# First attention: a chunk's positions are found directly behind its ranks, and sends move one pass ahead

**Trace summary.** One profiled execution on the slowest core, in us unless ns is written; L12 is line 12 of the kernel. 1 busy time (PEld: TensorE's weight loads), 2 busy tenths in 40 slices (PEclk: granted clock), 3 DMA queues, 4 the chain that ended last, 5 costly groups with the idle time before them and its releaser, 6 DMA issues. The chain is left out here.

```text
span 984.3 us, 28493 instructions
## 1 busy us (share of the span) xinstructions
PE 802.7 (82%) x9490; PEld 667.4 (68%) x9490; DVE 637.1 (65%) x2166; ACT 578.2 (59%) x1371; POOL 518.3 (53%) x645
## 2 busy tenths in 40 slices
PE   2799999999998514999995377887859989869997
PEld 1577777777776414999995255555537878759996
DVE  5688888888879451444464489998954566325554
ACT  2698899889887202666654277777756641113332
POOL 5012166566574763444445777777200745717777
PEclk9999999999999556999998599999988999969999
DMA  6011122122124622444333233333122213244441
GB/s 222 23 35 33 30 63 61 56 62 61 56 70 145 200 84 78 134 134 131 133 114 98 59 82 79 80 83 81 40 75 82 103 65 129 105 132 146 136 125 53
DMA packets 73720, 90.58 MB, mean 92 GB/s; under 512 B 24048, under 2 KB 56181, under 8 KB 73104
## 3 DMA queue, kind: packets, MB, share of 16 engines
q1 hardware_dynamic: 53872, 48.91, 16.9%
q0 software_dynamic: 17152, 39.36, 12.1%
q10 hardware_dynamic: 2592, 0.95, 0.4%
HBM read 50.47 MB, written 35.01 MB: 87 GB/s over the span
## 5 line engine op out<-in xcount | busy, mean ns | idle before, releaser
L1182 POOL DMA_INDIRECT f_rows_in<-f_xn_all,f_pos_i x128 | 125.1, 977 | 48.3 <-issue 37.2
L785 POOL DMA_INDIRECT a_got<-f_rows_out,f_pos_i x128 | 122.8, 959 | 41.5 <-issue 35.4
L1580 POOL DMA_INDIRECT out<-f1e_y,f1e_ids x72 | 76.4, 1062 | 43.5 <-DVE f1e_y L1639 26.9
L1182 POOL DMA_INDIRECT f_rows_in<-f1r_xn_all,f_pos_i x64 | 61.5, 961 | 67.1 <-DVEq L1249 30.7
L1588 POOL DMA_DIRECT2D f_rows_out<-f0e_y x80 | 44.0, 549 | 88.2 <-DVE f0e_y L1642 70.6
L394 DVE TENSOR_REDUCE a_mx<-a_ps_s 128x16 f32<-128x1024 f32 x64 | 77.7, 1214 | 14.6 <-PE a_ps_s L613 14.5
L1692 ACT ACTIVATE f0e_hT<-f0e_ps_h,f0e_w 128x256 f32<-128x256 f32 (+1 forms) x160 | 63.8, 450 | 38.7 <-PE f0e_ps_h L1722 38.7
L628 PE MATMUL a_ps_t<-ident,a_pr 128*128 128x128 f32 x512 | 72.0, 285 | 15.8 <-ACT a_xnT L562 12.2
L1642 DVE TENSOR_TENSOR f0e_y<-f0e_ps_y,f0e_w 128x256 f32<-128x256 f32 (+1 forms) x80 | 31.7, 397 | 81.0 <-PE f0e_ps_y L1732 80.0
L533 ACT ACTIVATE a_prT<-a_ps_t 128x512 f32<-128x512 f32 x128 | 69.5, 595 | 24.7 <-PE a_ps_t L628 24.7
L628 PEld LDWEIGHTS a_ps_t<-ident,a_pr 128*128 128x128 f32 x512 | 57.0, 144 | 35.5 <-ACT a_pr L526 20.1
(11 more groups left out here) (301 smaller groups left out, 1998.9 us busy)
## 6 DMA issues: line engine op xcount, KB each, us to landing
f1e_x<-f_rows_in SPq DMA_DIRECT2D x32, 272.0 KB, 2.8
f0e_x<-f_rows_in SPq DMA_DIRECT2D x64, 128.0 KB, 2.0
f_rows_out<-f0e_y POOLq DMA_DIRECT2D x64, 128.0 KB, 2.0
f_w<-in_f_w SPq DMA_DIRECT2D x16, 257.0 KB
x_sb<-in_x SPq DMA_DIRECT2D x4, 1024.0 KB, 6.3
ctxT<-in_ctxT SPq DMA_DIRECT2D x32, 128.0 KB, 2.1
a_kx<-a_kb SPq DMA_DIRECT2D x128, 32.0 KB
a_ctxT<-in_ctxT SPq DMA_DIRECT2D x32, 128.0 KB
```

Source lines behind the costliest of these rows:

```text
L785: pool.indirect_dma_start(got[:, n, k, :], None, N.rows_out[0:N.most, :], bass.IndirectOffsetOnAxis(ap=N.pos_i[:, k, t:t + 1], axis=0)).th ...
L1182: pool.indirect_dma_start(N.rows_in, bass.IndirectOffsetOnAxis(ap=N.pos_i[:, k, t:t + 1], axis=0), self.xn_all[:, t, :], None).then_inc(se ...
L1580: pool.indirect_dma_start(rows_of_out, bass.IndirectOffsetOnAxis(ap=ids[:, n, u:u + 1], axis=0), y[:, n, u, :], None, bounds_check=B * S - ...
```

**Starting point.**

- median of 3 runs: 984.78 us (984.74 to 985.33)
- the profiled execution's own time: 985.89 us
- its span in the profile: 984.3 us
- busy in the whole span: PE 82%, DVE 65%, ACT 59%, POOL 53%
- the sends, L1182 to f0's rows: x128, busy 125.1 us, 977 ns each
- idle ahead of them: 48.3 us, of which "issue" 37.2 us

**Reference program.**

```python
x = x + xattn0(layernorm(x), ctx, ctx, mask, ...)   # 16 heads of 8, causal
x = x + ffn0(layernorm(x), ...)                     # router, top 2 of 16 experts, GELU
x = x + xattn1(layernorm(x), ctx, ...)              # 2 heads of 64
x = x + ffn1(layernorm(x), ...)                     # top 1 of 8 experts, SiLU, and a shared expert
```

**Patch.**

`PLACES` is gone. A chunk's positions are computed in pass `RANKED`, at the end of DVE's pass, directly behind the reading of its ranks; the one chunk ranked in pass 32 keeps its place. POOL's list of tiles follows: a chunk may be sent from pass `RANKED + 1` on.

```diff
     RANKED = [i + 2 if i < NG else i + 1 for i in CHOOSES]
-    PLACES = [i + 1 if i < NG else i for i in RANKED]
@@ POOL
             for i in range(LAST_INVERSE + 1):
-                placed = [FIRST[c + 1] for c in range(len(CHUNKS)) if PLACES[c] < i]
+                placed = [FIRST[c + 1] for c in range(len(CHUNKS)) if RANKED[c] < i]
                 tiles = min(2 if i < 24 else 3, max(placed, default=0) - sent)
                 if i == LAST_INVERSE:
-                    at_hand = max(FIRST[c + 1] for c in range(len(CHUNKS)) if PLACES[c] < NG)
+                    at_hand = max(FIRST[c + 1] for c in range(len(CHUNKS)) if RANKED[c] < NG)
@@ DVE
                 for c in range(len(CHUNKS)):
-                    if PLACES[c] == i != RANKED[c]:
-                        K.places(dve, c, FIRST[c], CHUNKS[c])
-                    if PLACES[c] == i == RANKED[c] and added:
+                    if RANKED[c] == i == NG:
                         K.positions(dve, rank_ps, c, FIRST[c], CHUNKS[c])
                 if added:
                     add_output(i - 1)
                 if routed:
                     keep_logits(i - LATE)
                 for c in range(len(CHUNKS)):
-                    if PLACES[c] != i == RANKED[c]:
-                        K.read_ranks(dve, rank_ps, c, CHUNKS[c])
-                    if PLACES[c] == i == RANKED[c] and not added:
+                    if RANKED[c] == i != NG:
                         K.positions(dve, rank_ps, c, FIRST[c], CHUNKS[c])
@@ PE
-                    if i in RANKED and i in PLACES and within(i - 1, NG):
+                    if i in RANKED and i == NG:
                         pe.wait_ge(K.read, RANKED.index(i) + 1)
```

**After the run.** The kernel now needs 0.88% more time.

The changed kernel takes 996.99 us, median of 4 runs (994.76 to 1001.84), against 984.76 us of the kernel before (984.19 to 985.33). The ratio is 1.0088, with a 95% interval of 1.0048 to 1.0127. It became slower, by more than the forecast range allowed. In a later series it took 996.66 us beside 986.85 us of the kernel before, ratio 1.0101 (1.0042 to 1.0159).

A forecast was written before the change was run, and what follows sets the result against it. It took a pass of the first attention as bound by a ring over DVE, POOL, ACT and PE. To 984.8 us it added 8.0 for early chunks and took off 7.4 for earlier sends: 985.4 us, between 981.5 and 989.0.

The forecast's parts named there:

- five early chunks, wait alone: First attention, passes behind the ranks of chunks 0 to 4: 1.6 us of new delay each, 8.0 us together.
- the two late chunks, 5 and 6: Passes where DVE is full anyway or POOL's chain starts behind sends: moving their placing costs about nothing.
- sends one pass ahead: POOL, end of first attention: 20 sends instead of 26 ahead of the last variance chain, 7.6 us, taken as 7.4 us gained.
- The exposure of the placing: DVE between ranks and statistics: six dependent steps, 1.68 us, delay the odd pass; 1.6 us taken per early chunk.
- the chain through the aggregate and POOL: Odd pass: DVE's aggregate holds POOL's variance (waited 1.73 us), then ACT's second norm (0.26 us), then PE's transposes (0.70 us).
- The end: Last POOL chain started directly behind sends; six fewer ahead save 7.6 us, taken as 7.4 since tile 52 may wait.
- The other side: First attention: placing partly absorbed, five chunks at 1.0 us each, 982.4 us; faster by over 0.2% had chance 0.25.

**Why the forecast was wrong.**

The forecast was 985.4 us, in a range of 981.5 to 989.0; the time was 996.99 us. It had the kernel 0.6 us slower and gave slower by over 0.2% a chance of 0.32, so the direction came out by a narrow difference of two larger terms, and the size was far off. The sum can be laid beside the measured one, for the stretch from DVE's peak of pass 1 to the last send, which grew from 335.4 to 344.0 us (8.6 us; the profiled span grew by 8.9):

| term | forecast | measured in the traces |
|---|---|---|
| five early chunks, wait alone | +8.0 | +8.0 (with the gap on PE filled) |
| the two late chunks, 5 and 6 | about 0 | +2.5 (+2.3 with the gap on PE filled) |
| falls of TensorE's clock | not in the sum | +5.7 (+6.0 in a second profile) |
| sends one pass ahead | -7.4 | -7.6 |
| sum | +0.6 | +8.6 |

**The main cause.** A chunk's 1.7 us of placing was put ahead of the statistics of an odd pass, one that has an aggregate. There it holds DVE's first peak with ACT's exponential behind it, and a chain over four engines: statistics and aggregate on DVE, the variance on POOL, the second norm on ACT, transposes on PE. The pass from peak to peak becomes 1.8 us longer (9.6 to 11.4 us), and with PE idle for 1.3 us the clock falls at times. At its old place, ahead of the output's addition, most of the placing was hidden: three passes around a chunk took 27.5 us, ranking and placing included, against 26.8 for three passes without a chunk; with the new place and a steady clock they took 29.3. With the five early chunks alone placed so, and the sends untouched, the kernel took 1001.43 us where the kernel before took 989.28 in the same series, ratio 1.0137 (1.0096 to 1.0179). Of the 12.2 us between the medians of the changed kernel and the kernel before, the profiled runs place 8.6 in this stretch; where the rest lies is not shown.

**The exposure of the placing was right in its sum, and its path in part.** The forecast read from POOL's 1.73 us and ACT's 0.26 us of waiting that nothing on this chain had slack, and took 1.6 us a chunk. With the gap filled, so that the clock stayed, five chunks cost 8.0 us. That the sum is met so closely is in part luck: over its three passes each of the first three chunks cost 1.8 us, the fourth 1.6 and the fifth 0.9. And the chain through the aggregate and POOL, which the forecast put first, carries the smaller part. Three passes around a chunk take 29.3 us with the placing ahead of the aggregate, 28.7 with the same steps directly behind the aggregate but ahead of the peak, and 27.5 with them behind both peaks: 0.6 us is the aggregate, 1.2 us the late peak. With the steps behind the aggregate ACT's wait for POOL was back at 0.27 us, the clock did not fall before 321 us in the profile, and the kernel took 987.84 us beside 989.28 (ratio 0.9993, 0.9965 to 1.0022).

**The step that failed most: the sum counted waits at a fixed clock.** The forecast saw the new delay end at PE ("PE's transposes 0.70 us") and did not ask what the idle PE would do to PE's own speed. In the profiled run the clock fell to half behind the new gap in passes 9, 17 and 21, which made them 3.1, 1.0 and 1.55 us longer than the like pass 13: +5.7 us, a term that the sum did not have. With 24 bf16 matmuls of unused result in the gap (1.50 us) these falls were gone from the profile, the first attention was 5.7 us shorter, and the kernel took 988.65 us beside 989.28 (ratio 1.0006, 0.9975 to 1.0037), where the changed kernel took 996.66 beside 986.85. In a second profile of the changed kernel four falls cost 6.0 us, 1.6 of it behind a gap of 0.94 us that the kernel before has too. In "TensorE: Matmul & The Clock Gate", part 1, the Trainium skill says that a monitor of TensorE's activity switches its clock between two levels, and that the stretches over which it looks run freely and do not start anew with the kernel. The traces are in line with both: 1.00 and 0.50 are the granted clock in stretches without a change, and two profiles of one program had their falls in passes 9, 17, 21 and in passes 9, 17, 25, 27.

**The two late chunks were mis-sized.** The forecast let them (5 and 6, ranked in passes 28 and 30) cost nothing, since DVE is full in their passes and POOL's chain stands behind sends. In the traces they cost 2.5 us: passes 28 and 29 together took 0.7 us more, pass 30 another 2.6, and 0.8 us of this was hidden behind POOL's sends in pass 31, whose chain began 0.3 us behind the pass's peak instead of 1.1. Why pass 30 grew by more than a placing takes (1.7 us) was not tried.

**The end was right.** Six sends fewer ahead of POOL's last chain were to bring 7.6 us, less a little. From the chain of pass 31 to that of pass 33 it took 27.90 us before and 20.28 after: 7.62 us. With the two late chunks alone placed early the attention was 5.3 us shorter than before; but over the whole kernel this stayed inside the noise (986.24 us beside 989.28, ratio 0.9976, 0.9948 to 1.0005), and in the profiled run a later, untouched stage took 73 us at a clock of 0.87 instead of 67 at 0.94.

**The other side** that the forecast named, five chunks at 1.0 us each and 982.4 us, did not come. Around the first chunk only the second pass gave something back where the clock stayed (9.47 to 8.94 us), and the third lost as much (8.41 to 8.94). The fifth chunk alone cost near 1.0 us (0.9).

What stays open is how much of the difference between runs of one program (994.76 to 1001.84 us) is from the falls in the attention and how much from later stages: only profiled runs show where the clock fell.

**What to carry to other kernels.**

Work that is moved to an engine's earliest free moment may land in front of a chain that other engines wait for; look at the first instruction behind the new place and at who waits for it, and compare with who waited at the old place. Where a new wait ends at TensorE, add to the wait what its clock may do: a gap of 1.3 us in six passes was followed here by falls that cost 5.7 us, beside 10.5 us of the waits themselves. Measure a gain stage by stage, from one marker to another, since a later stage at another clock may hide it, as it did here in one profile (73 us instead of 67).

**What the runs showed of the hardware.**

A gap of 1.34 us on PE (1.74 us for its weight loads), in passes 9, 13, 17, 21, 25 and 29, was followed by a fall of the clock in some passes and not in others: in the profiled run behind pass 9 it was at 0.53 for 7 us, behind pass 13 with the same gap it did not fall at all. While it was down, eight transposes took 1.94 us instead of 1.06, and the other engines waited longer for PE: DVE 2.49 us ahead of the first peak of pass 10, against 0.96 us ahead of that of pass 14, and ACT 2.05 us instead of 0.69. A gap of 0.94 us was followed by a fall once, in pass 27 of a second profile, and in the first profile a gap of 0.95 us in the same pass was not.

Matmuls whose result nobody reads were enough to keep the clock at 1.00 in those passes of the one profile taken: 24 of 128x128 bf16 in 1.50 us in each gap, with ACT's wait for POOL as it was (2.07 us) and the passes between 8.94 and 8.96 us.
